# A decoder layer on one core: the last four steps of the fused stage in an order of their own

### What is the reference?

```python
x = _layernorm(x + _L0_attn_ref(x, ...))             # 16 heads
x = _layernorm(x + _L0_xattn_ref(x, ctx, ctx, mask)) # 1500 context rows
x = _layernorm(x + _L0_ffn_ref(x, ...))              # x rounded to fp8, one product
x = _layernorm(x + _L1_attn_ref(x, ...))             # causal scores, no softmax
x = _layernorm(x + _L1_xattn_ref(x, ctx, ctx, ...))  # softmax over the same 1500 rows
x = _layernorm(x + _L1_ffn_ref(x, ...))              # 8 experts, the two best of each token

logits = xf @ wg.T + bg
vals, idx = jax.lax.top_k(logits, 2)                 # the weights are their softmax
for e in range(8):
    h = silu(xf @ Wgate[e].T) * (xf @ Wup[e].T)
    out = out + h @ Wdown[e].T * weights[:, e:e + 1]
```

### What does the change do?

The pipeline's steps now end at s = 15, and what steps 16 to 19 did is written out in one straight order for each engine. The choice groups become tiles 12 and 13, then 14, then 15 (before: 12 to 14, then 15). The choice is split into `rank_experts` and `pick`, and for tile 14 the normalising of tile 15's attention output (`outer`) stands between them. The maximum of the scores of tiles 14 and 15 is taken in three parts (`top`) and then joined (`largest`). Two PSUM places change for the last tiles (P_OV_LAST, P_PV2_LAST). The logits of tile 13 are asked for ahead of the scores of tile 15. All in all the work in the matrix products is the same.

```diff
-        CHOICES = [(0, 4), (4, 4), (8, 4), (12, 3), (15, 1)]
+        CHOICES = [(0, 4), (4, 4), (8, 4), (12, 2), (14, 1), (15, 1)]
+        GAP_DONE = [17 if first + width <= 3 * QT else 16 for first, width in CHOICES]
-        STEPS = range(-1, T + 4)
+        STEPS = range(-1, T)
...
 GpSimd
+            root(3, T15)
...
+            scatter([8])
+            root(4, T15)
...
+            root(5, T15)
+            root(6, T13)
...
+            nc.gpsimd.tensor_tensor(xb2[T15 % 2], X[:, T15, :], rows[:, R_XBV, :], ALU.add).then_inc(YS["xb"], 1)
+            scatter([9, 10, 11])
+            root(6, T14)
+            scatter([12])
+            root(6, T15)
+            scatter([13, 14, 15])
...
 TensorE
+            nc.tensor.matmul(P_FY, tr[0][:, XQT, :], wf[:], start=True, stop=True).then_inc(CS["fy"], 1)
+            key_side(T14, tr[0])
+            values_of(YS, T13, 0)
...
+            nc.tensor.transpose(P_X3T, X3, ident).then_inc(CS["xt"], 1)
+            values_of(YS, T13, 1)
...
+                m = nc.tensor.matmul(P_H[:, 128 * n:128 * (n + 1)], w1[:, n, :], X3T, start=True, stop=True)
+            m.then_inc(CS["h"], 1)
+            values_of(YS, T13, 2)
...
+            scores_by_third(T14, 0)
...
+            scores_by_third(T14, 1)
...
+            scores_by_third(T14, 2)
...
+            probabilities(0, YS, P[1], T14)
+            pe.wait_ge(CS["x4"], T15 + 1)
+            nc.tensor.transpose(P_TR[:, 128:256], X[:, T15, :], ident).then_inc(TR["pe"], 1)
+            probabilities(1, YS, P[1], T14)
+            pe.wait_ge(TR["act"], T + 3)
+            key_side(T15, tr[1])
+            row_turned(T13)
+            probabilities(2, YS, P[1], T14)
+            logit(T13)
+            pe.wait_ge(YS["qT"], 2 * T15 + 2)
+            scores_by_third(T15, 0)
+            scores_by_third(T15, 1)
+            scores_by_third(T15, 2)
...
+                values_of(YS, T14, third)
+            counting(3)
...
+            probabilities(0, YS, P[1], T15)
...
+            values_of(YS, T15, 0)
+            row_turned(T14)
+            values_of(YS, T15, 1)
+            logit(T14)
+            values_of(YS, T15, 2)
+            moe(EX)
+            pe.wait_ge(YS["on"], T15 + 1)
+            pe.wait_ge(RS["lb"], T14 + 1)
+            nc.tensor.transpose(P_O, on2, ident).then_inc(YS["ot"], 1)
...
+            counting(4)
+            for n in range(EX + 1, EX + 3):
+                moe(n)
+            row_turned(T15)
+            for n in range(EX + 3, EX + 5):
+                moe(n)
+            logit(T15)
+            for n in range(EX + 5, EX + 8):
+                moe(n)
+            counting(5)
+            for n in range(EX + 8, 3 * EX):
+                moe(n)
...
 ACT
+            outer(T13)
+            second_exponential(T14)
...
+            key_side(T15)
+            row_turned(T13)
+            copy_probabilities(YS, T14, 2, None)
+            copy(sent[1][:, T13, 0:C], X[:, T13, :], RS["x2"])
+            second_exponential(T15)
+            outer(T14)
...
 DVE
+            def top(t, third):
...
+                nc.vector.tensor_reduce(tops[:, t - T14, third:third + 1], ps[:, third, 0:4 * SP], AX.X, ALU.max).then_inc(YS["top"], 1)
...
+            copy_probabilities(YS, T14, (XS["pv"], T))
+            logit(T13)
+            choose(3)
+            for third in range(3):
+                top(T15, third)
+            largest(T15)
+            difference(3)
+            outer(T14)
+            read_number(3)
+            place_rows(3)
+            residual(T14)
+            sixth_moments(T14)
+            copy_probabilities(YS, T15, (XS["pv"], T))
+            normal(6, X[:, T14, :], res[:, 2, :], T14, YS["x"])
+            weigh(3)
+            logit(T14)
+            rank_experts(4)
+            outer(T15)
+            pick(4)
+            residual(T15)
+            sixth_moments(T15)
+            difference(4)
+            normal(6, X[:, T15, :], res[:, 2, :], T15, YS["x"])
+            read_number(4)
+            place_rows(4)
+            weigh(4)
+            logit(T15)
+            choose(5)
+            difference(5)
+            read_number(5)
+            place_rows(5)
+            weigh(5)
```

More of the change, by code:

```diff
@@ L168, in program @@
         qbias = sb("qbias", [128, U])
+        tops = sb("tops", [128, 2, 3])
         act_nudge = sb("act_nudge", [128, 1])
@@ L218, in program @@
         P_V, P_OV, P_PV2 = bank(3, 0), bank(3, 128), bank(5, 0)
+        P_OV_LAST, P_PV2_LAST = bank(7, 128), bank(0, 0)
         def block_buffer(first, n):
@@ L253, in program @@
         CS = group("c", "fy res x3 xt xT h hg w2m q2 v2 s am av ao lw lb r2 x4 fb")
-        YS = group("x2", "km qT s nb p pt PTa PTd pv rl on ot oT vm xb res x")
+        YS = group("x2", "third top km qT s nb p pt PTa PTd pv rl on ot oT vm xb res x")
         RS = group("r", "zero x2 xt xT lg lb pf dv scattered table")
         RN = 20
-        CHOICES = [(0, 4), (4, 4), (8, 4), (12, 3), (15, 1)]
+        CHOICES = [(0, 4), (4, 4), (8, 4), (12, 2), (14, 1), (15, 1)]
         CLOSES = {first + width - 1: g for g, (first, width) in enumerate(CHOICES)}
+        GAP_DONE = [17 if first + width <= 3 * QT else 16 for first, width in CHOICES]
+        T15, T14, T13, T12 = T - 1, T - 2, T - 3, T - 4
         def choice_of(t):
@@ L469, in fused @@
                     scatter([e - QT])
-                if s in (T, T + 1):
-                    scatter([8 + 2 * (s - T)])
                 if live(x):
@@ L491, in fused @@
                     nc.gpsimd.tensor_tensor(xb2[c % 2], X[:, c, :], rows[:, R_XBV, :], ALU.add).then_inc(YS["xb"], 1)
[L492 to L497, removed]
             for s in STEPS:
                 fused(s)
+            root(3, T15)
+            pool.wait_ge(CS["x3"], T15 + 1)
+            pool.wait_ge(CS["lw"], T15 - 1)
+            nc.gpsimd.tensor_tensor(lnb[T15 % 2], X3, rows[:, R_LNB, :], ALU.add).then_inc(CS["lb"], 1)
+            scatter([8])
+            root(4, T15)
+            pool.wait_ge(CS["ao"], T15 + 1)
+            pool.wait_ge(CS["x4"], T15)
+            nc.gpsimd.tensor_tensor(z5, y4, rows[:, R_LNW, :], ALU.mult).then_inc(CS["lw"], 1)
+            pool.wait_ge(CS["lw"], T15 + 1)
+            pool.wait_ge(CS["lb"], T15 + 1)
+            nc.gpsimd.tensor_tensor(z5, z5, lnb[T15 % 2], ALU.add).then_inc(CS["r2"], 1)
+            root(5, T15)
+            root(6, T13)
+            pool.wait_ge(CS["x4"], T15 + 1)
+            pool.wait_ge(YS["res"], T14)
+            nc.gpsimd.tensor_tensor(xb2[T15 % 2], X[:, T15, :], rows[:, R_XBV, :], ALU.add).then_inc(YS["xb"], 1)
[4 more added lines that the diff above has]
+            scatter([13, 14, 15])
             def step_e(r, u):
@@ L634, in values_of @@
             def values_of(G, t, third):
-                acc = P_PV if G is XS else P_PV2
+                acc = P_PV if G is XS else P_PV2 if t < T15 else P_PV2_LAST
                 if third == 1:
@@ L725, in fused @@
                         moe(n)
[L726 to L730, removed]
                 if live(x):
@@ L822, in fused @@
                         probabilities(n, YS, P[1], d)
[L823 to L827, removed]
                 if live(x):
@@ L832, in fused, with row_turned @@
                     nc.tensor.transpose(P_R, X[:, x, :], ident).then_inc(RS["xt"], 1)
[L833 to L838, removed]
             for s in STEPS:
                 fused(s)
+            def row_turned(t):
+                pe.wait_ge(YS["x"], t + 1)
+                nc.tensor.transpose(P_R, X[:, t, :], ident).then_inc(RS["xt"], 1)
@@ new lines, in logit, with key_side, scores_by_third @@
+            def logit(t):
+                pe.wait_ge(RS["xT"], t + 1)
+                nc.tensor.matmul(P_LG, rT, wg[:], start=True, stop=True).then_inc(RS["lg"], 1)
+            def key_side(t, turned):
+                nc.tensor.matmul(P_KM, xwl[:], turned[:, XT, :], start=True, stop=True)
+                nc.tensor.matmul(P_KB, turned[:, XT, :], cols[:, XQK:XQK + 1], start=True, stop=True).then_inc(YS["km"], 1)
+            def scores_by_third(t, third):
+                for b in range(2):
+                    m = nc.tensor.matmul(ps[HALF * b:HALF * (b + 1), third, 0:4 * SP], q2T[:, HALF * b:HALF * (b + 1)],
+                                         ctxT[:, t % RINGT, b, 4 * SP * third:4 * SP * (third + 1)], start=True, stop=True)
+                m.then_inc(YS["s"] if third == 2 else YS["third"], 1)
@@ new lines, in _ @@
+            logit(T12)
+            pe.wait_ge(CS["ao"], T14 + 1)
+            pe.wait_ge(qz, QZ * (T15 + 1))
+            nc.tensor.transpose(P_TR[:, 0:128], sent[1][:, T15, 0:C], ident)
+            pe.wait_ge(CS["x4"], T14 + 1)
+            nc.tensor.transpose(P_TR[:, 128:256], X[:, T14, :], ident).then_inc(TR["pe"], 1)
+            pe.wait_ge(TR["act"], T + 2)
+            pe.wait_ge(RS["lb"], T12 + 1)
+            nc.tensor.matmul(P_FY, tr[0][:, XQT, :], wf[:], start=True, stop=True).then_inc(CS["fy"], 1)
@@ new lines, in _ @@
```

(211 more changed lines are left out.)

13 lines of the change are left out of this document (1 added, 12 removed).

### What did one profiled run look like?

How to read it: one execution, slowest core, us unless ns; L and a number is a source line. 1 busy time by engine, 2 the same in 40 slices (tenths; PEclk the granted TensorE clock), 3 DMA queues, 4 the chain that set the end, 5 groups by cost and what they waited for, 6 DMA issues and landing times.

```text
span 651.8 us, 15073 instructions
## 1 busy us (share of the span) xinstructions
PE 567.7 (87%) x5237; PEld 432.5 (66%) x5238; DVE 403.5 (62%) x1249; ACT 353.0 (54%) x709; POOL 186.7 (29%) x354
## 2 busy tenths in 40 slices
PE   4899896888999999999999999999777589999930
PEld 2566564664776677667766676767446489999930
DVE  3799973345665676777667876668536535445535
ACT  2566552455576557646765666566322646666503
POOL 3033222012221222123323223332341414443432
PEclk9999987989999999999999999999759989999985
DMA  3599951110264246514642563250234111111132
GB/s 95 168 285 300 213 141 49 46 31 21 49 143 119 65 103 143 119 50 126 153 107 70 126 152 96 62 145 10 64 92 138 37 30 51 45 48 45 49 120 83
DMA packets 30727, 64.93 MB, mean 100 GB/s; under 512 B 5556, under 2 KB 16572, under 8 KB 30668
## 3 DMA queue, kind: packets, MB, share of 16 engines
q1 hardware_dynamic: 28244, 59.61, 35.9%
q0 software_dynamic: 2144, 4.43, 2.5%
q10 hardware_dynamic: 280, 0.11, 0.1%
HBM read 50.36 MB, written 13.78 MB: 98 GB/s over the span
## 4 chain that ended last, share of the span: by engine, by line
PE 65%; DVE 14%; issue 8%; DMA 6%; POOL 3%; ACT 3%; SPq 1%; POOLq 0%; DVEq 0%; ACTq 0%
PE ps L643 11%; PE ps L629 11%; PE ps L858 9%; PE ps L624 6%; PE ps L617 5%; PE ps L865 5%; DMA t<-in_x 4%; PE ps L578 2%; PE ps L558 2%; PE ps L751 2%; PE ps L530 2%; DVE ctxT L1160 1%; POOL rstd L446 1%; DVE st L1141 1%; PE ps L719 1%
## 5 line engine op out<-in xcount | busy, mean ns | idle before, releaser
L446 POOL TENSOR_TENSOR rstd<-vare,minus_half 128x1 f32<-128x1 f32 x80 | 44.1, 552 | 242.7 <-DVE vare L1148 241.8
L629 PE MATMUL ps<-ctxT,t 128*64 128x500 f32 x384 | 100.0, 614 | 2.2 <-DVE ctxT L1160 1.5
L643 PE MATMUL ps<-ring,PT 125*64 125x128 f32 x1536 | 94.4, 277 | 0.0
L643 PEld LDWEIGHTS ps<-ring,PT 125*64 125x64 f32 x1536 | 84.7, 139 | 3.4 <-issue 1.2
L858 PE MATMUL ps<-ctxT 128*128 128x128 f32 x560 | 70.8, 281 | 0.0
L858 PEld LDWEIGHTS ps<-ctxT 128*128 128x128 f32 x560 | 67.0, 196 | 0.4
L624 PEld LDWEIGHTS ps<-kc,P 128*125 128x125 f32 x384 | 47.2, 194 | 19.9 <-issue 16.1
L929 ACT ACTIVATE PT<-ps 125x512 f32<-125x512 f32 x64 | 37.9, 594 | 40.4 <-PE ps L624 40.4
L624 PE MATMUL ps<-kc,P 128*125 128x128 f32 x384 | 56.0, 292 | 3.4 <-ACT P L984 2.3
L1047 ACT ACTIVATE ctxT<-ring 128x512 f32 x70 | 40.1, 621 | 34.4 <-PE ps L858 31.9
L617 PE MATMUL ps<-kc,ring 125*128 125x125 f32 x384 | 53.3, 284 | 1.0 <-DVE ctxT L1160 0.5
(11 more groups left out here) (235 smaller groups left out, 1087.5 us busy)
## 6 DMA issues: line engine op xcount, KB each, us to landing
ring<-in_ctx SPq DMA_DIRECT2D x16, 1344.0 KB
P<-mask_scaled SPq DMA_DIRECT2D x32, 375.0 KB, 5.7
routed<-zeros SPq DMA_DIRECT2D x4, 1950.0 KB, 14.3
ring<-in_ctx SPq DMA_DIRECT2D x16, 156.0 KB
ctxT<-routed SPq DMA_DIRECT2D x35, 65.0 KB, 1.8
wdown<-in_L_ffn_Wdown SPq DMA_DIRECT2D x4, 512.0 KB, 4.1
ring<-expert_out SPq DMA_DIRECT2D x3, 512.0 KB
t<-in_x SPq DMA_DIRECT2D x28, 28.0 KB
```

The costliest lines, as they stand in the source:

```text
L446: nc.gpsimd.tensor_tensor(rstd[:, v:v + 1], vare[:, v:v + 1], minus_half[:], ALU.pow).then_inc(LN[k]["rs"], 1)
L629: m = nc.tensor.matmul(ps[HALF * b:HALF * (b + 1), third, 0:4 * SP], q[:, HALF * b:HALF * (b + 1)], ctxT[:, t % RINGT, b, 4 * SP * third:4 ...
L643: m = nc.tensor.matmul(acc[HALF * b:HALF * (b + 1), :], PT[0:SP, c, HALF * b:HALF * (b + 1)], ctx_in[t % RING][0:SP, SC * b + c, :], start ...
```

### What were the times without the change?

| | |
|---|---|
| median of 3 runs | 655.95 us (653.74 to 656.23) |
| the profiled execution: its own time | 653.73 us |
| the profiled execution: span | 651.8 us |
| mean granted TensorE clock | 0.946 |
| TensorE busy | 567.7 us, 87% of the span |
| DVE / ACT / GpSimd busy | 403.5 / 353.0 / 186.7 us |
| HBM | 50.36 MB read, 13.78 MB written |

### What did the forecast say?

Where the change acts, a chain through DVE, ACT and GpSimd was taken as the bound, with TensorE waiting. Terms of 3, 1, 2 and 1.5 us sum to 7.5 us, giving 648.5 us, range 643.5 to 653.5 us.

### What happened to the run time?

The kernel now needs 1.1% less time.

| | before | after |
|---|---|---|
| median | 655.54 us (653.74 to 656.23, 4 runs) | 647.94 us (645.0 to 650.29, 4 runs) |
| ratio, 95% interval | | 0.9886 (0.9847 to 0.9926) |
| the profiled execution: its own time | 653.73 us | 647.83 us |
| the profiled execution: span | 651.8 us | 645.9 us |
| mean granted TensorE clock | 0.946 | 0.953 |

The changed kernel is 7.6 us faster in the medians, and the interval lies clear of 1. The forecast was 648.5 us. The expert stage did not change (from its first product to the end it takes 129.9 us before and 130.5 us after), so the gain lies in the drain. I measure the drain from the start of tile 15's feed-forward product to the issue of the first expert block's load: 461.73 to 520.03 us before, 462.27 to 513.47 us after, 58.30 against 51.20 us. That is 7.10 us less.

What follows compares the result with a forecast made beforehand.

Steps and rivals of the forecast that it cites:

- Where the end is set: From 463.14 us, TensorE's busy stretches alternate with waits for a chain through DVE, ACT and GpSimd; no matmul is removed.
- Earlier X3: Tile 15's transpose of normalised feed-forward output, behind one third of tile 13's values, comes about 2 us sooner; 3 us counted.
- The scores' clock: Granted clock noted at 0.62 to 0.81 in several stretches from 463.14 us; no gain counted for it.
- Maximum in thirds, exponential ahead of the outer copy, choice in front: Tile 15's maximum and exponential: 3 us gross, but choosing tiles 12 and 13 now stands ahead; 1 us counted.
- Splitting the choice: Between tile 14's logits and tile 15's second cross-attention output, ranking one tile replaces the whole choice: 2 us.
- Two scatters behind the weights instead of a backlog of eight: At the drain's end, tiles 12 to 14 go out earlier, leaving two scatters behind tile 15's weights: 1.5 us.
- The way to the other side: Choice holds tile 15's maximum, six scatters (7.6 us) hold tile 14's rstd, clock stays low: 660 us; slower by over 0.5%: 0.06.

### Why the time came out as forecast, and which steps were wrong

The main cause is the new order of the four engines in the drain, not the new groups. With the groups put back and the order kept, the kernel took 645.37 us against 654.78 us (ratio 0.9856, 0.9805 to 0.9907); with the groups alone on the old order it took 652.92 us (0.9978, 0.9947 to 1.0008). The change itself stands at 0.9886 (0.9847 to 0.9926), 647.94 us.

The forecast sum was 7.5 us and the drain is 7.10 us shorter, but that agreement is luck in part. The four terms of the forecast (3, 1, 2 and 1.5 us) came to 2.06, -0.05, 0.10 and 1.45 us, 3.56 us in all. The other 3.54 us came from places for which nothing was forecast: 2.46 us from TensorE's clock under the last scores, 0.70 us in the last choice, and 0.38 us between on2 and the last logits. Step by step:

- **Where the end is set.** That the drain is a chain through DVE, ACT and GpSimd with TensorE waiting held: the stages before and after kept their length.
- **Earlier X3 (forecast 3 us).** X3 of tile 15 no longer stands behind all of tile 13's values: its transpose starts 3.24 us behind the feed-forward product, before it 6.00 us. That is 2.76 us, but at x4 2.06 us are left. The second third of tile 13's values, which the new order puts between X3's transpose and the products that need it, ran at 1.2 GHz and took 1.98 us, where the last third took 1.09 us at 2.4 GHz. In the profile of the kernel before, the clock happened to come back early: tile 13's values took 3.89 us there, and 5.09 to 5.20 us in four other kernels with the old order, which reach x4 19.15 to 19.26 us behind the feed-forward product. Against them the gain would be 2.8 us. So the 3 us were about right where the clock is low in both orders, and too large by about 1 us for these two profiles. No run moved X3 alone, so this term is read from profiles and not isolated.
- **The scores' clock (no term; 2.46 us).** This is the step that failed by omission. I noted the low clock and counted nothing for it. The last scores took 5.27 us before, at a granted clock of 0.50 (1.2 GHz), and 2.81 us after. In the new order TensorE waits 3.05 us for tile 14's exponential and starts again at 478.46 us; the clock falls at about 479.1 us, TensorE stays at work with transposes, key side and logits, and the clock is back at 2.4 GHz at about 482.5 us, just as the scores begin. Before, it fell at about 475.5 us, TensorE was idle for about 3 of the 5 us ahead of the scores, and the clock came back only at about 489 us, behind them. All three kernels with the new order ran these scores in 2.73 to 2.85 us, and the kernels with the old order in 4.90 to 5.27 us, but for the one whose waits were filled. That the clock is on the path was shown by that one: the old order with forty unused transposes in the waits ran its scores in 2.73 us and took 650.56 us against 652.57 us (0.9960, 0.9927 to 0.9993). The Trainium skill, page "TensorE: Matmul & The Clock Gate", section "HAM oscillation — how this bites in real kernels", describes a kernel whose bursts of products alternate with waits for DMA, so that each burst starts at the low clock. These traces agree in part: the scores before, behind waits for DVE and ACT, ran at 1.2 GHz from end to end, but the burst behind the wait of 3.05 us began at 2.4 GHz and lost it about 0.7 us later.
- **Maximum in thirds, exponential ahead of the outer copy, choice in front (forecast 1 us net).** Tile 15's maximum is taken in thirds under the scores, and its exponential goes ahead of tile 14's outer copy on ACT, but the choice of tiles 12 and 13 stands before both. From the scores' end to the exponential 4.10 us became 3.39, a gain of 0.71 us; the steps put between x4 and the scores, which the forecast did not price, took 0.76 us away. The terms behind the net were seen rightly: on the old order, thirds and exponential alone gained 2.64 us at that place, and in the changed order without the choice of tiles 12 and 13 the exponential stood 1.46 us behind the scores, so that choice costs 1.9 us.
- **Splitting the choice (forecast 2 us).** This step was wrong: the exponential to on2 of tile 15 took 8.56 us before and 8.46 after. I counted 2 us of tile 14's choice (497.26 to 501.50 us) as exposed ahead of on2, but tile 15's values ran under it until 499.79 us, so on2 (at 501.05 us) waited at most 1.26 us for the choice; after, on2 still starts 0.98 us behind the values. The values themselves start 1.07 us sooner behind the exponential, but their three thirds, with tile 14's row and logits between them, take from 491.95 to 496.04 us, 4.09 us where 2.84 us were enough before. In the new order the split does count: with the choice whole the drain was 0.95 us longer, in one profile.
- **Two scatters behind the weights instead of a backlog of eight (forecast 1.5 us).** This term had the right size. From tile 15's weights (done at 513.51 us before, 508.40 us after) to the first block's load, 6.52 us became 5.07: 1.45 us. The choice of tile 15 itself became 0.70 us shorter, as its difference no longer stands behind the count; 0.38 us came between on2 and the last logits. But the new groups that remove the backlog cost the 1.9 us above, and the drain with and without them differs by only 0.34 us.
- **The way to the other side (the fixed orders collide: the choice in front holds the maximum, six scatters hold tile 14's normalising, 660 us).** The choice in front did hold up the maximum and six scatters did run in a row, but the last of these was over at 487.3 us, 5 us ahead of tile 14's variance. It cost 1.9 us, not a turn to 660 us.

2.06 + (2.46 - 0.76 + 0.71) + 0.10 + 0.38 + 2.15 is the 7.10 us; the last term is the 0.70 and 1.45 us. What stays open: how far order and clock can be told apart. No run had the new order with its scores at half clock, and when the clock falls differs from profile to profile. That the clock came back in time because TensorE had more to do just ahead of the scores is how I read the traces; only the filled waits of the old order test it. The difference of 2.6 us between the medians with and without the new groups lies within their intervals.

### What carries over to other kernels?

In a drain, a low granted clock under the longest products of the chain is a term of the sum. Look at what the new order leaves TensorE to do just ahead of them, and at whether that work fills the waits. An operation that seems to stand in front of another costs only what sticks out behind the input that the other waits for anyway. And work pulled forward on a shared engine (here, a choice of experts on DVE) is paid in front of whatever it now precedes. Time it apart from the rest of the change.

### What did the runs show of the hardware?

- Unused transposes of 128 columns at full clock cost about 0.12 us each on TensorE (seventeen took 2.06 us). Forty of them bought 2.5 us on products of 5.27 us; with seventeen, the clock fell at about the end of a wait of 1.6 us, the products took 4.90 us, and the time shows no gain (0.9988, 0.9963 to 1.0013).
- The first half-clock stretch of the drain does not stand at the same place in each profile, though the work ahead of it is nearly the same: it began in 458 to 460 us before, ahead of the feed-forward product (461.73 us), and in 462 to 464 us after, at that product (462.27 us). It moves single profiles: the same 48 products behind it took 3.89 us in one profile of the old order and 5.09 to 5.20 us in four others, and x4 came 0.7 to 0.8 us later in those.
- A scatter's bar is not the transfer. The last one before ended at 518.43 us on GpSimd, and its data had landed at 519.85 us. The Trainium skill, page "Perfetto Trace Analysis", section "DMA Instruction — SWDGE (GPSIMD)", says that the bar ends when the descriptors are written. These traces agree: 2.4 us from issue to landing for bars of 0.96 us.
